# Reciprocal row sums spread over head partitions by a block transpose and DMAs through DRAM, in a two-layer graph attention kernel

### What is the reference?

```python
def L0(x, adj):
    weight = adj * jnp.exp(jnp.einsum('bqd,bkd->bqk', x @ Wq_w.T + Wq_b, x @ Wk_w.T + Wk_b))
    weight = weight / jnp.sum(weight, axis=2, keepdims=True)
    return jnp.einsum('bqk,bkd->bqd', weight, x @ Wv_w.T + Wv_b)

def L1(x, adj):                       # 8 heads of 32
    q, k, v = proj(Wq, bq), proj(Wk, bk), proj(Wv, bv)
    scores = jnp.einsum('bhqd,bhkd->bhqk', q, k) * 32 ** -0.5 * (adj + adj)[:, None]
    attn = jax.nn.softmax(scores, axis=-1)
    ctx = jnp.einsum('bhqk,bhkd->bhqd', attn, v)      # heads side by side
    return ctx @ Wo.T + bo

x = layernorm(x + L0(x, adj))
x = layernorm(x + L1(x, adj))
```

### What was edited?

The GpSimd widening, the four TensorE transposes and the ScalarE copy go. VectorE writes the 16 reciprocals of a partition into the first 16 columns of a 32-column tile (the rest is zero) and transposes it in 32x32 blocks. SyncE stores the four blocks to DRAM, waits for them, and loads each head's row from there onto the 32 partitions of its head with four broadcast loads. In SyncE's list this stands behind the loads of x and adj_front, and ahead of adj_heads and the next stack. `r_sb` is doubled.

```diff
@@ orders of the engines
-scores:2 x1T transpose:2 attend_last r
+scores:2 x1T transpose:2 attend_last
-exp:2 q copy:2 r copy:3
+exp:2 q copy:2 copy:3
-neg:1 x1_plus rsum_wide x_plus
+neg:1 x1_plus x_plus
@@ tiles
-        rsum = sb("rsum", [C, HEADS])
-        rsum_wide = sb("rsum_wide", [C, D])
-        r_sb = sb("r_sb", [GROUPS, N])
+        rsum = sb("rsum", [HD])
+        rsum_turned = sb("rsum_turned", [HD])
+        r_sb = [sb(f"r_sb{i}", [GROUPS, N]) for i in range(2)]
+        r_rows = nc.dram_tensor("r_rows", (2, HEADS, C, P), F32, kind="Internal").ap()
@@ SyncE
+            def spread_rsum(g):
+                sp.wait_ge(rsum_turned_done, g.count())
+                sp.nop(nofuse=True)
+                if (g + (-1)).started:
+                    sp.wait_ge(oT_done, (g + (-1)).count())
+                    sp.nop(nofuse=True)
+                for b in range(P // HD):
+                    sp.dma_start(r_rows[g.parity, :, :, HD * b:HD * b + HD].rearrange("h c i -> c h i"),
+                                 rsum_turned[HD * b:HD * b + C * HEADS, :]).then_inc(rows_stored, 16)
+                sp.wait_ge(rows_stored, g.count(16 * (P // HD)))
+                sp.nop(nofuse=True)
+                for r in range(PER_GROUP):
+                    sp.dma_start(r_sb[g.parity][HD * r:HD * r + HD, :, :],
+                                 r_rows[g.parity].rearrange("(g r) c i -> r g (c i)", r=PER_GROUP)[r].unsqueeze(0)
+                                 .to_broadcast([HD, GROUPS, N])).then_inc(r_landed[g.parity], 16)
...
                     load_adj(nxt, adj_front, adjf_landed)
+                if tail.valid:
+                    spread_rsum(tail)
                 if mid.valid:
@@ GpSimd
-                def tail_rsum_wide():
-                    pool.wait_ge(rsum_done, tail.count())
-                    if (tail + (-1)).started:
-                        pool.wait_ge(r_full, (tail + (-1)).count())
-                    pool.nop(nofuse=True)
-                    nc.gpsimd.tensor_scalar(rsum_wide[:].rearrange("p c (h d) -> p (c h) d", d=HD),
-                                            rsum[:].rearrange("p c h -> p (c h)").unsqueeze(2).to_broadcast([P, C * HEADS, HD]),
-                                            1.0, 0.0, ALU.mult, ALU.add).then_inc(rsum_wide_done, 1)
@@ TensorE
                 def mid_k():
-                    if tail.started:
-                        pe.wait_ge(r_done, tail.count())
+                    if t.started:
+                        pe.wait_ge(v1_done, t.count())
...
-                def tail_r():
-                    pe.wait_ge(rsum_wide_done, tail.count())
-                    pe.wait_ge(v1_done, t.count())
-                    for gr in range(GROUPS):
-                        for c in range(C):
-                            mm = nc.tensor.transpose(
-                                r_ps[:, gr, c * P:(c + 1) * P],
-                                rsum_wide[:, c, gr * P:(gr + 1) * P], ident[:])
-                    mm.then_inc(r_full, 1)
@@ ScalarE
-                def tail_r():
-                    act.wait_ge(r_full, tail.count())
-                    nc.scalar.copy(r_sb[:], r_ps[:]).then_inc(r_done, 1)
@@ VectorE
                 def tail_rsum():
                     dve.wait_ge(probs_done, tail.count(HEADS * C))
-                    nc.vector.reciprocal(rsum[:], row_sum[tail.parity][:]).then_inc(rsum_done, 1)
+                    if tail.peeled and tail.offset == 0:
+                        dve.wait_ge(rsum_clear, 1)
+                    nc.vector.reciprocal(rsum[:, 0:C * HEADS], row_sum[tail.parity][:].rearrange("p c h -> p (c h)")).then_inc(rsum_done, 1)
+                    if (tail + (-1)).started:
+                        dve.wait_ge(rows_stored, (tail + (-1)).count(16 * (P // HD)))
+                    dve.wait_ge(rsum_done, tail.count())
+                    nc.vector.transpose(rsum_turned[:], rsum[:]).then_inc(rsum_turned_done, 1)
...
                 def tail_oT():
-                    dve.wait_ge(r_done, tail.count())
+                    dve.wait_ge(r_landed[tail.parity], tail.count_of_parity(16 * PER_GROUP))
                     dve.wait_ge(oT_full, tail.count(GROUPS))
-                    nc.vector.tensor_tensor(oT_sb[:], oT_ps[:], r_sb[:], ALU.mult).then_inc(oT_done, 1)
+                    nc.vector.tensor_tensor(oT_sb[:], oT_ps[:], r_sb[tail.parity][:], ALU.mult).then_inc(oT_done, 1)
```

More of the change, by code:

```diff
@@ L234, in build @@
         work = [bank(f"work{i}") for i in range(3)]
-        v1_ps, r_ps, k_ps, p0T_ps = [work[0]] * 4
+        v1_ps, k_ps, p0T_ps = [work[0]] * 3
         g_ps, q_ps, v0_ps, xT_ps = [work[1]] * 4
@@ L251, in build @@
         x1T_full, q_full, k_full, v1_full = (sem(n + "_full") for n in ("x1T", "q", "k", "v1"))
-        score_full, pT_full, oT_full, r_full, y_full = (sem(n + "_full") for n in ("score", "pT", "oT", "r", "y"))
+        score_full, pT_full, oT_full, y_full = (sem(n + "_full") for n in ("score", "pT", "oT", "y"))
         xT_hi_done, xT_lo_done, g_hi_done, g_lo_done, v0_hi_done, v0_lo_done = (
@@ L262, in build @@
         pT_by_act, pT_by_dve = sem("pT_by_act"), sem("pT_by_dve")
-        rsum_wide_done = sem("rsum_wide_done")
-        rsum_done, r_done, oT_done, oT_hi_done, oT_lo_done, h1_done = (
-            sem(n + "_done") for n in ("rsum", "r", "oT", "oT_hi", "oT_lo", "h1"))
+        rsum_turned_done, rsum_clear, rows_stored = sem("rsum_turned_done"), sem("rsum_clear"), sem("rows_stored")
+        r_landed = [sem(f"r_landed{i}") for i in range(2)]
+        rsum_done, oT_done, oT_hi_done, oT_lo_done, h1_done = (
+            sem(n + "_done") for n in ("rsum", "oT", "oT_hi", "oT_lo", "h1"))
         stats_done, mean_var_done, var_eps_done, rstd_done = (
@@ L398, in _ @@
             nc.gpsimd.memset(minus_half[:], -0.5).then_inc(consts_made, 1)
+            nc.gpsimd.memset(rsum[:], 0.0).then_inc(rsum_clear, 1)
             pool.wait_ge(ident_zero, 1)
@@ L471, in step @@
                 stages = {"rstd0": (mid, lambda: inverse_deviation(0, mid)), "x_plus": (front, front_x_plus),
-                          "rsum_wide": (tail, tail_rsum_wide), "oT_lo": (tail, tail_oT_lo), "x1_plus": (t, heads_x1_plus),
+                          "oT_lo": (tail, tail_oT_lo), "x1_plus": (t, heads_x1_plus),
                           "rstd1": (tail, lambda: inverse_deviation(1, tail)), "norm1": (tail, tail_normalise)}
@@ L679, in front_a0 @@
                     mm.then_inc(a0_full, 1)
-                stages = {"v1": (t, heads_v1), "g": (front, front_g), "x1T": (mid, mid_x1T), "r": (tail, tail_r), "q": (mid, mid_q),
+                stages = {"v1": (t, heads_v1), "g": (front, front_g), "x1T": (mid, mid_x1T), "q": (mid, mid_q),
                           "s0": (front, front_s0), "k": (mid, mid_k), "v0": (front, front_v0), "y": (tail, tail_y),
@@ L787, in tail_oT @@
                     nc.scalar.copy(oT_hi[:], oT_sb[:]).then_inc(oT_hi_done, 1)
-                stages = {"g": (front, front_g), "x1T": (mid, mid_x1T), "r": (tail, tail_r), "q": (mid, mid_q),
+                stages = {"g": (front, front_g), "x1T": (mid, mid_x1T), "q": (mid, mid_q),
                           "p0": (front, front_exp), "k": (mid, mid_k), "v0": (front, front_v0), "p0T": (front, front_p0T),
```

### What did one profiled run look like?

The page is one execution under the profiler, slowest core; times in us unless marked ns, Lnnn a source line. Parts: engine busy times, 40 slices in busy tenths (PEclk is TensorE's granted clock), DMA queues, the critical chain, the costliest instruction groups (busy, mean ns, idle before and its releaser), DMA issues.

```text
span 753.6 us, 22516 instructions
## 1 busy us (share of the span) xinstructions
PE 703.3 (93%) x6192; PEld 635.2 (84%) x6192; DVE 645.7 (86%) x2289; ACT 563.9 (75%) x1677; POOL 318.5 (42%) x711
## 2 busy tenths in 40 slices
PE   6789999999999999999999999999999999999783
PEld 6778898888889988888898888889888888988661
DVE  1788989999998999999899999989999999999761
ACT  2457888777778887777878777788878778788672
POOL 1123533454454345545434454543445454344433
PEclk9999999999999999999999999999999999999997
DMA  5166555546665454666555456655545665554440
GB/s 167 43 155 155 130 136 142 138 130 162 167 156 127 129 138 130 155 167 163 129 126 138 130 149 167 167 127 132 138 130 141 167 167 131 133 139 100 122 117 29
DMA packets 79445, 103.06 MB, mean 137 GB/s; under 512 B 11840, under 2 KB 46656, under 8 KB 79424
## 3 DMA queue, kind: packets, MB, share of 16 engines
q1 hardware_dynamic: 78608, 102.28, 53.7%
q10 hardware_dynamic: 816, 0.53, 0.2%
HBM read 27.27 MB, written 8.39 MB: 47 GB/s over the span
## 4 chain that ended last, share of the span: by engine, by line
PE 42%; DVE 17%; ACT 13%; issue 13%; POOL 11%; DMA 1%; SPq 1%; POOLq 1%; DVEq 1%; ACTq 0%
PE work L491 20%; PE pT_ps L500 7%; ACT probs L725 5%; POOL rstd L411 5%; PE oT_ps L570 4%; DVE masked L853 4%; DVE x L974 4%; PE work L500 4%; PE score_ps L587 3%; POOL out L423 3%; PE work L646 3%; ACT pT L732 2%; ACT parts L769 1%; ACT p L779 1%; DVE p0T_lo L834 1%
## 5 line engine op out<-in xcount | busy, mean ns | idle before, releaser
L725 ACT ACTIVATE probs<-masked,neg_max 128x256 f32<-128x256 f32 x512 | 257.2, 509 | 81.8 <-POOL neg_max L431 61.6
L431 POOL TENSOR_SCALAR neg_max<-row_max 128x2 f32<-128x2 f32 x256 | 56.1, 219 | 369.5 <-DVE row_max L853 362.2
L853 DVE CUSTOM_DVE_ANT_0 masked<-score_ps,adj_heads 128x256 f32<-128x256 f32 x512 | 195.2, 419 | 10.1 <-PE score_ps L587 6.1
L500 PE MATMUL pT_ps<-ident,probs 128*128 128x128 f32 x1024 | 149.6, 273 | 1.8 <-ACT probs L725 1.0
L500 PEld LDWEIGHTS pT_ps<-ident,probs 128*128 128x128 f32 x1024 | 116.8, 140 | 4.9 <-issue 1.2
L587 PE MATMUL score_ps<-stacks 128*128 128x256 f32 x512 | 113.6, 304 | 2.8 <-DMA stacks<-parts 2.7
L732 ACT COPY pT<-pT_ps 128x512 f32<-128x512 f32 x192 | 114.2, 595 | 2.6 <-PE pT_ps L500 2.5
L725 ACT ACTIVATION_READ_ACCUMULATOR probs<-masked,neg_max 128x1 f32 x512 | 100.0, 195 | 0.0
L587 PEld LDWEIGHTS score_ps<-stacks 128*128 128x128 f32 x512 | 78.4, 191 | 3.7 <-DMA stacks<-parts 2.5
L500 PE MATMUL work<-ident,x 128*128 128x128 f32 x256 | 47.6, 289 | 27.4 <-DVE x L974 22.0
L570 PE MATMUL oT_ps<-pT,v 128*32 128x256 f32 x1024 | 69.2, 388 | 0.7 <-ACT pT L732 0.7
(11 more groups left out here) (130 smaller groups left out, 2215.1 us busy)
## 6 DMA issues: line engine op xcount, KB each, us to landing
stacks<-parts SPq DMA_DIRECT2D x512, 128.0 KB, 2.3
x<-in_x SPq DMA_DIRECT2D x32, 256.0 KB, 2.8
adj_front<-in_adj SPq DMA_DIRECT2D x32, 256.0 KB, 3.0
adj_heads<-in_adj SPq DMA_DIRECT2D x32, 256.0 KB, 3.4
out_x<-out SPq DMA_DIRECT2D x32, 256.0 KB, 2.3
wk_sb<-in_L_gnn_Wk_w ACTq DMA_DIRECT2D x1, 256.0 KB, 4.0
wq_sb<-in_L_gnn_Wq_w SPq DMA_DIRECT2D x1, 256.0 KB, 4.3
wv_sb<-in_L_gnn_Wv_w ACTq DMA_DIRECT2D x1, 256.0 KB, 5.1
```

What stands on the lines that cost most here:

```text
L431: nc.gpsimd.tensor_scalar(neg_max[:, h, :], row_max[:, h, :], -SCALE, 0.0, ALU.mult, ALU.add).then_inc(neg_max_done, 1)
L500: mm = nc.tensor.transpose(dst[:, a, c * P:(c + 1) * P], src[:, c, a * P:(a + 1) * P], ident[:])
L725: nc.scalar.activation(probs[h % RING][:, c, :], masked[h % RING][:, c, :], ACT.Exp, bias=neg_max[:, h, c:c + 1], scale=SCALE, accum_out=r ...
L853: nc.vector.tensor_tensor_reduce(masked[h % RING][:, c, :], score_ps[h % 2][:, c, :], adj_heads[g.parity][:, c, :], 1.0, LOWEST, ALU.mult, ...
```

### How long did it take before?

| | |
|---|---|
| median of 3 runs | 751.64 us (751.32 to 753.8) |
| profiled execution, span | 753.6 us |
| mean granted TensorE clock | 0.989 |
| TensorE matmul, busy | 703.3 us (93%) |
| VectorE, busy | 645.7 us (86%) |
| ScalarE, busy | 563.9 us (75%) |
| GpSimd, busy | 318.5 us (42%) |
| DMA, bytes and mean rate | 103.06 MB, 137 GB/s |
| shares of the chain that ended last | PE 42%, DVE 17%, ACT 13%, issue 13%, POOL 11%, DMA 1% |

### Did it help?

Run time went up by 9.7%.

The changed kernel takes 826.02 us (median of 4 runs, 821.07 to 830.67) against 751.87 us before; the ratio is 1.0975, 95% interval 1.0917 to 1.1032. The profiled execution spans 824.2 us. TensorE's mean granted clock in it is 0.967, where it was 0.989.

A forecast was written before the change was run, and what follows sets the result against it. TensorE set the pace before, busy 93%; the prediction expected SyncE's queue to delay the multiply and its loop to bound the kernel. 751.6 + 84 (steady steps) + 4 (last graph) = 840, given as 838 us, between 798 and 870.

The forecast's parts named there:

- the late multiply is not absorbed: VectorE is nearly dense from the multiply to the low part of k, so the 2.9 us delay is passed on.
- the ring: Multiply, low part of k, next stack's issues, loads, stores, next multiply: the delay returns each step, 84 us over about 29.
- TensorE's saving: Removed row-sum transposes (0.42 us) and the gap before them (0.41): 0.83 us a step, some 26 us, vanishing in idle time.
- The size of the delay: VectorE's multiply by the reciprocals starts at 406.9 in place of 403.98, 2.9 us late.
- The chain from the last load's issue to the multiply: From 399.0: stores issue 1.84 us, land 1.9, loads issue 2.0, land 1.9, waits 0.3; multiply at 406.9.
- the last graph: At the kernel's end no other work hides the transfers: about 4 us more.
- The term of the steady part: About 29 steps of the steady part take 2.9 us more each, 84 us.
- the rival: Stores and loads end before 403.98, multiply on time, TensorE keeps 0.83 us a step: about 726 us; faster had chance 0.05.
- The way to the other side: The eight small issues and their landings end before the multiply at 403.98: about 726 us; faster had chance 0.05.

### Why was the prediction right in its outcome, and where it was off?

**The cause.** The kernel got slower, 826.0 against 751.9 us, because the multiply of the attention output by the reciprocals waits for transfers that stand late in SyncE's in-order queue: 99.3 us of VectorE's idle time, in all 32 graphs. With that wait alone taken away, and all stores, loads and the block transpose kept, the kernel took 725.5 us. So the wait is worth 100.5 us, and the rest of the change is a gain: 26 us against 751.9 us, 30 against the 755.6 us that the kernel before took beside this one.

**That the late multiply is not absorbed: right.** The forecast was that the delay is passed on through a ring, each piece waiting for the one before it: multiply, low part of k, 16 stack issues, loads, stores, broadcast loads, next multiply. The chain that ended last runs round exactly this, 54% on SyncE's queue and 15% in transfers, and the distance from multiply to multiply grew from 21.44 to 23.76 us. With the four stores and four broadcast loads moved ahead of the output store and the loads of x and adj_front, the ring was summed beforehand to 21.5 us and 756 us; it measured 21.46 us and 756.9 us. That TensorE's saving vanishes in its new idle time was right too: TensorE is busy for 85% of the span, where it was 93%.

**The size of the delay: 2.9 us forecast, 2.3 measured, about 2.1 of them passed on.** The chain from the last load's issue to the multiply was put at 7.9 us and took 7.3. Within it the four stores were mis-sized one way, 2.5 us of issue in place of the 1.84 taken from four small loads, and the landings the other: 1.1 us from the end of the stores' issue until the loads began, and 1.7 us from the end of the loads' issue to the multiply, where 1.9 stood for each; the loads took 1.75 us to issue, not 2.0. Of the 2.3 us 0.3 are made up at once, as VectorE takes 3.7 us from the multiply to the end of the low part of k, where it took 4.0. The forecast passed the whole delay on, 29 times 2.9 us, and allowed 4 us more for the last graph. Up to the 28th graph the intervals grew by 2.14 us each, 58 us, where 2.9 would give 78; the last four intervals grew by 14 us, where the forecast had 10 (two times 2.9 and the 4). Together that is 72 us in place of 88, and so 826 us in place of the sum of 840, which was given as 838. The term of the steady part was too large, that of the end too small. The Trainium skill, page "DMA: Bandwidth & Descriptors", section "Latency and other measured facts", gives a fixed cost of about 2 us for a transfer. The trace agrees: the profile after has 2.0 us from issue to landing for the 64 KB loads, and the last store of a graph counts 1.64 us in the chain.

**TensorE's saving: the step that failed.** It was put at 0.83 us a graph: 0.42 us of the transposes and a gap of 0.41 us before them, said to be the only one around 400 us. Both came from a row of the weight loads. TensorE's matmul rows in the kernel before:

```profile
398.06 0.44 PE L500 MATMUL work<-ident,x 128*128 128x128 f32 x2 [0.30 <-DVE x L974]
...
398.87 1.07 PE L570 MATMUL oT_ps<-pT,v 128*32 128x256 f32 x16
399.87 0.66 PE L646 MATMUL work<-ident,rsum_wide 128*128 128x128 f32 x4
400.28 0.49 PE L587 MATMUL score_ps<-stacks 128*128 128x256 f32 x2
```

The attention matmuls run up to the transposes at 399.87, so the transposes cost only the 0.41 us from there to the next scores at 400.28. The gap in the weight loads stays when the transposes go: without them the weight loads of the next scores stand idle for 0.41 us behind the attention. The kernel that leaves the reciprocals' whole path out showed it: 739.6 us, 12 us less than 751.9 (16 less than the 755.6 beside it), and 21.06 us from multiply to multiply, 0.38 less. The forecast's sum took no saving in, so this step bears on the rival's 726 us and not on the 838. The other half of the gain has another cause that the prediction did not see. TensorE's matmuls did have a gap, at 398.06 above: a wait for VectorE's normalising operation, 22.0 us over the kernel before. The 0.21 us block transpose in VectorE's list shifts VectorE's two normalising operations and GpSimd's additions against each other, so that they hardly run side by side; they take 0.41 us each in place of 0.82, and TensorE stops waiting for them. With this transpose alone added to the kernel without the path the time fell from 739.6 to 722.9 us, and TensorE's wait for these operations from 21.4 to 4.8 us. That the gain came close to the 26 us forecast was luck: two gains of about the same size, one of them not foreseen.

**The way to the other side: not met.** The rival, that the transfers end before the multiply needs them, was put at 726 us. They do not end in time: the multiply waits for them in all 32 graphs. With the wait taken away the kernel took 725.5 us, which agrees with the rival's number only by the luck just told.

**What stays open.** A kernel with the multiply moved behind the low part of k was to open the ring. Its wait for the loads went (3 in place of 32), but the product then reached ScalarE, GpSimd and the output projection late, TensorE waited 89.6 us for it, and the time was 821.0 us. Whether a schedule exists that hides the round trip and keeps the 26 us was not settled.

### What carries over to other kernels?

A transfer that feeds a compute engine should be costed from where it stands in its queue, not from when its data is ready: here the data was ready 3.7 us before the queue took it, and moving these eight small issues ahead of three others gave back 69 of 74 us. Look whether what waits for it also releases what stands before it in that queue; then the delay comes back every round. Before time is credited for work taken off an engine, read the gaps in that engine's own rows (matmuls, not weight loads), and run the kernel without the work.

### What did the runs show that was not expected?

An issue on SyncE's queue does not cost by its bytes: 0.58 us for a 2 KB store from 16 partitions to DRAM, 0.43 us for a 64 KB broadcast load, 0.60 us for a 128 KB copy between tiles, 0.39 us for a 256 KB load of 128 partitions. Four stores, a wait and four loads are 7.1 us from the first issue to the use of the data.

A normalising operation on VectorE (128x256, f32) took 0.41 us by itself and 0.82 us where GpSimd added two tiles beside it. It was this, and not the transfers, that made the kernel with less work the slower one: 739.6 us without the block transpose, 722.9 us with it, and 725.5 us with all transfers besides and no wait for them.
